# A post-LN attention and FFN kernel on eight cores: all keys projected ahead of the last two V steps, 46 row maxima taken in those steps, and the product copied by VectorE

**Profiler page.** How to read it: one execution, slowest core, us unless ns; L and a number is a source line. 1 busy time by engine, 2 the same in 40 slices (tenths; PEclk the granted TensorE clock), 3 DMA queues, 4 the chain that set the end, 5 groups by cost and what they waited for, 6 DMA issues and landing times.

```text
span 2371.7 us, 41127 instructions; the slowest of 8 cores (2347.9 to 2371.7 us)
## 1 busy us (share of the span) xinstructions
PE 2296.1 (97%) x15056; PEld 1163.2 (49%) x15056; DVE 987.7 (42%) x1416; ACT 828.8 (35%) x1425; POOL 346.5 (15%) x288
## 2 busy tenths in 40 slices
PE   6999999999999999999999989999999999999997
PEld 2444444444455555555555554444444444444443
DVE  2320000000999999999956652122222211111212
ACT  0001000000589999999989990000002100000011
POOL 3021111111200000000056850000001000000001
PEclk9888999999999999999999999999999999999999
DMA  9964976886595544445677775432229665222377
GB/s 144 156 96 65 147 98 93 109 113 90 94 117 69 69 63 63 63 61 87 108 135 249 267 232 189 153 94 76 76 76 292 202 211 165 84 76 76 129 224 259
DMA packets 152206, 306.58 MB, mean 129 GB/s; under 512 B 13264, under 2 KB 111568, under 8 KB 141904
## 3 DMA queue, kind: packets, MB, share of 16 engines
q0 software_dynamic: 102192, 102.84, 33.6%
q1 hardware_dynamic: 43632, 156.56, 21.2%
q10 hardware_dynamic: 6192, 44.57, 5.4%
HBM read 352.23 MB, written 79.69 MB: 182 GB/s over the span
## 4 chain that ended last, share of the span: by engine, by line
PE 87%; ACT 6%; DMA 3%; issue 3%; DVE 1%; POOL 0%; ACTq 0%; DVEq 0%; SPq 0%; POOLq 0%
PE acc L37 86%; DMA arena<-wkT 2%; ACT arena L1055 2%; ACT arena L528 1%; ACT arena L1041 1%; DMA arena<-wbb_d 1%; ACT arena L1073 1%; ACT arena L502 0%; ACT arena L510 0%; PE acc L801 0%; PE acc L399 0%; POOL arena L111 0%; POOL arena L104 0%; ACT arena L1061 0%; ACT arena L1067 0%
## 5 line engine op out<-in xcount | busy, mean ns | idle before, releaser
L37 PE MATMUL acc<-arena 128*128 128x512 bf16 (+2 forms) x13952 | 2268.3, 322 | 60.7 <-DMA arena<-wkT 20.5
L37 PEld LDWEIGHTS acc<-arena 128*128 128x128 bf16 x13952 | 1097.7, 98 | 1167.8 <-issue 217.7
L462 DVE TENSOR_REDUCE arena<-acc 128x1 f32<-128x1024 f32 x512 | 591.2, 1214 | 24.7 <-PE acc L37 22.3
L528 ACT ACTIVATE arena<-acc 128x512 bf16<-128x512 f32 x1024 | 547.7, 604 | 29.8 <-PE acc L37 16.2
L1112 ACT ACTIVATE arena<-arena,epsc 128x1 f32<-128x1 f32 x16 | 4.7, 294 | 868.8 <-DVE arena L1027 865.9
L1017 DVE TENSOR_TENSOR arena<-acc,arena 128x512 bf16<-128x512 f32 x96 | 65.6, 690 | 442.9 <-PE acc L37 442.7
L222 DVE TENSOR_TENSOR arena<-acc,arena 128x512 bf16<-128x512 f32 x32 | 21.8, 690 | 408.4 <-PE acc L37 408.4
L772 POOL TENSOR_SCALAR arena<-arena 128x2048 f32<-128x2048 bf16 x15 | 30.7, 2049 | 920.2 <-ACT arena L1118 897.7
L753 POOL TENSOR_TENSOR arena<-arena 128x1024 f32<-128x1024 f32 x64 | 149.1, 2364 | 37.1 <-DMA arena<-xrow 37.1
L111 POOL DMA_DIRECT2D arena<-xrot x96 | 71.7, 750 | 471.7 <-PE acc L37 460.8
L1012 DVE TENSOR_TENSOR acc<-acc,arena 128x512 f32<-128x512 f32 x32 | 22.1, 692 | 281.2 <-PE acc L37 281.2
(11 more groups left out here) (62 smaller groups left out, 430.3 us busy)
## 6 DMA issues: line engine op xcount, KB each, us to landing
arena<-wbb_d SPq DMA_DIRECT2D x176, 512.0 KB, 3.7
arena<-xrot POOLq DMA_DIRECT2D x96, 512.0 KB, 9.8
wbb_d<-wbT POOLq DMA_DIRECT2D x32, 1024.0 KB, 11.6
arena<-xrow SPq DMA_DIRECT2D x32, 1024.0 KB, 8.7
out<-arena ACTq DMA_DIRECT2D x30, 1024.0 KB, 10.1
x2T_d<-arena ACTq DMA_DIRECT2D x12, 1024.0 KB, 4.7
arena<-x2T_d SPq DMA_DIRECT2D x24, 512.0 KB, 6.3
arena<-c_bB SPq DMA_DIRECT2D x22, 256.0 KB, 5.0
```

What stands on the lines that cost most here:

```text
L37: return pe.matmul(o, l, r, start=st, stop=sp, skip_group_check=True)
L462: dve.reduce_max(a[:, m:m + 1], S[i % 2], AX.X, negate=True).then_inc(s_sr, 1)
L528: act.activation(probs[s % 6][:, k * 512:k * 512 + 512], R[r % NE], AF.Exp).then_inc(s_exp, 1)
```

**Old kernel.**

| | us |
|---|---|
| time before, median of 3 runs (2355.68 to 2357.43) | 2357.13 |
| profiled execution, its own time | 2373.21 |
| its span, slowest core (2347.9 to 2371.7 over the cores) | 2371.7 |
| TensorE busy | 2296.1 (97%) |
| VectorE busy | 987.7 (42%) |
| ScalarE busy | 828.8 (35%) |
| first early reduction of the maxima starts at | 591.5 |
| first exponential of attention starts at | 619.2 |
| last reduction of the maxima ends at | 1210.5 |

**Reference program.**

```python
qk = (x @ Wqk_w.T + Wqk_b).reshape(b, n, H, E, 2)          # H = 8, E = 64
q, k = transpose(qk[..., 0]), transpose(qk[..., 1])        # b, H, n, E
v = transpose((x @ Wv_w.T + Wv_b).reshape(b, n, H, E))
scores = einsum('bhqd,bhkd->bhqk', q, k)
attn = softmax(scores, axis=-1) / HEAD_DIM ** 0.5          # HEAD_DIM = 512
out = einsum('bhsl,bhlv->bhsv', attn, v)
x = layernorm(x + out_in_rows @ Wo_w.T + Wo_b)             # D = 4096
# FFN: x @ W_base.T + b_base + top-2 gated LoRA of 8 experts, rank 16
x = layernorm(x + ffn(x))
```

**Change tried.**

- Stage 1 takes its steps in another order: the four key and query steps, KV V KV V KV KV, then V V. All keys stand ten steps in instead of eleven. The waits for free banks are worked out from two lists in place of the hand-written cases.
- The slots for early scores cover the last two V steps: 18 scores by queries in the first of them, 28 in the second, and none behind it. The key copies, the ones and query loads that they need come earlier; the ones for four heads are written by GpSimd between its loads of x.
- In attention the scores by queries start 46 ahead and are spread evenly, 466 over 491 steps, so that the lead falls to 20; a third query buffer and four sets of maxima make room for it.
- The copy of a unit's product out of PSUM moves from ScalarE to VectorE, and the reduction of a unit's 16 maxima to 4 gets a place of its own in the order of VectorE. The first two products of a unit are made four steps late instead of three.

```diff
     STEPS = [("KQ", 512 * s) for s in range(4)]
-    for s in range(4):
-        STEPS += [("KV", T + 512 * s), ("V", 512 * s)]
+    STEPS += [("KV", T), ("V", 0), ("KV", T + 512), ("V", 512), ("KV", T + 1024), ("KV", T + 1536),
+              ("V", 1024), ("V", 1536)]
+    by_act = [0 if i < 2 or kind == "V" else 8 if kind == "KQ" else 4 for i, (kind, _) in enumerate(STEPS)]
+    by_dve = [0 if kind == "KQ" else 4 for kind, _ in STEPS]
...
+            if 90 <= n < 94:
+                ones(pool, n - 90)
...
     def tensor(pe, during_last):
         def free(i, o):
-            kind, s = STEPS[i][0], (i - 4) // 2
             if i == 2:
                 pe.wait_ge(s_evd, 56 + o + 1)
-            elif kind == "KQ":
-                pe.wait_ge(s_eva, 8 * (i - 3) + o + 1)
-            elif kind == "V":
-                pe.wait_ge(s_evv, 8 * s + (o - 4) + 1)
-            elif s == 0:
-                pe.wait_ge(s_eva, 8 + o + 1)
-            elif o < 4:
-                pe.wait_ge(s_eva, 16 + 4 * (s - 1) + o + 1)
+                return
+            before = max(b for b in range(i) if o >= 4 or STEPS[b][0] != "V")
+            if by_dve[before] and o >= 4:
+                pe.wait_ge(s_evv, sum(by_dve[:before]) + (o - 4) + 1)
             else:
-                pe.wait_ge(s_evv, 8 * (s - 1) + 4 + (o - 4) + 1)
+                pe.wait_ge(s_eva, sum(by_act[:before]) + o + 1)
...
-                    if n >= NX - 8:
-                        during_last(pe, g, o - 4)
+                    if n >= NX - 16:
+                        during_last(pe, 4 * (n - NX + 16) + o - 4)
...
-            if i == len(STEPS) - 1:
-                before_last(dve)
+            if i >= len(STEPS) - 2:
+                before_last(dve, i - len(STEPS) + 2)
...
-    racc = [K["f32"](O_MC + 520 + i * 32, 16) for i in range(2)]
-    qm = [B(O_RING + i * 512, 512) for i in range(2)]
+    racc = [K["f32"](O_MC + 520 + i * 32, 16) for i in range(4)]
+    qm = [B(O_RING, 512), B(O_RING + 512, 512), B(O_BV, 512)]
     qe = [B(O_RING + 1024 + i * 512, 512) for i in range(2)]
...
-    EARLY = 18
+    EARLY = (18, 28)
+    NEARLY = sum(EARLY)
+    LAST = NS - 1 - 16 - LEAD
...
     def late(kp):
-        return 3 if kp < 2 else 2
+        return 4 if kp < 2 else 2
 
     def due(s):
-        return min(NS, s + 1 + 16 + LEAD)
+        return min(NS, NEARLY - (-(s + 1) * (NS - NEARLY)) // (LAST + 1))
 
     def load_k(sp, h):
         b, hp = (h % 2) * 64, h // 2
         sp.wait_ge(K["q_eva"], 28 + hp + 1)
-        sp.wait_ge(K["q_mm"], 88 if h < 4 else 96)
+        sp.wait_ge(K["q_mm"], 80 if h < 4 else 96)
...
+    def for_maxima(u):
+        return qm[u % 2 if u < 4 else (u + 1) % 3]
...
-        for h in range(8):
+        for h in range(4):
+            load_k(sp, h)
+        sp.wait_ge(s_sf, 16)
+        load_q(sp, qm, d_qm, 2)
+        sp.wait_ge(s_sf, 32)
+        load_q(sp, qm, d_qm, 3)
+        for h in range(4, 8):
             load_k(sp, h)
         for u in range(NU):
             if u + 1 < NU:
                 if u > 0:
                     sp.wait_ge(s_rb, ring(16 * u - 1, 1) + 1)
                 load_q(sp, qe, d_qe, u + 1)
-            if u + 2 < NU:
-                sp.wait_ge(s_sf, 16 * u + 16)
-                load_q(sp, qm, d_qm, u + 2)
+            if u + 4 < NU:
+                sp.wait_ge(s_sf, 16 * u + 32)
+                sp.wait_ge(K["q_evv"], 32)
+                load_q(sp, qm, d_qm, u + 4)
...
+    def ones(pool, h):
+        pool.wait_ge(K["q_mm"], 80 if h < 4 else 96)
+        pool.memset(kTf[64:128, h * (NK // 2):h * (NK // 2) + NK // 2], ONES2).then_inc(s_one, 1)
+
     def gpsimd(pool):
         pool.wait_ge(K["q_ones"], 1)
-        for h in range(8):
-            pool.wait_ge(K["q_mm"], 88 if h < 4 else 96)
-            pool.memset(kTf[64:128, h * (NK // 2):h * (NK // 2) + NK // 2], ONES2).then_inc(s_one, 1)
+        for h in range(4, 8):
+            ones(pool, h)
...
-    def tensor_early(pe, g, r):
-        if 0 <= 4 * (g - 3) + r < EARLY:
-            score(pe, 4 * (g - 3) + r)
+    def tensor_early(pe, slot):
+        if 0 <= slot - 12 < EARLY[0]:
+            score(pe, slot - 12)
+        if 0 <= slot - 32 < EARLY[1]:
+            score(pe, EARLY[0] + slot - 32)
...
-        issued = EARLY
-        for i in range(EARLY, due(-1)):
-            score(pe, i)
-        issued = due(-1)
+        issued = NEARLY
         pe.wait_ge(K["q_evv"], 32)
         turn(0)
...
     def maximum(dve, i):
         u, m = i // 16, i % 16
-        a = racc[u % 2]
         if m == 0:
-            wait_pos(dve, s_mc, u - 1)
+            wait_pos(dve, s_mc, u - 3)
         dve.wait_ge(s_sf, i + 1)
-        dve.reduce_max(a[:, m:m + 1], S[i % 2], AX.X, negate=True).then_inc(s_sr, 1)
-        if m == 15:
-            dve.wait_ge(s_sr, i + 1)
-            if u == 0:
-                dve.wait_ge(s_zero, 6)
-            if u >= 2:
-                dve.wait_ge(s_rb, ring_turn(u - 2) + 1)
-            dve.tensor_reduce(by_tile(mcol[u % 2], 65)[:, :, 64:65], by_tile(a, 4), AX.X, ALU.min
-                              ).then_inc(s_mc, 1)
+        dve.reduce_max(racc[u % 4][:, m:m + 1], S[i % 2], AX.X, negate=True).then_inc(s_sr, 1)
+
+    def of_unit(dve, u):
+        dve.wait_ge(s_sr, 16 * u + 16)
+        if u == 0:
+            dve.wait_ge(s_zero, 6)
+        if u >= 2:
+            dve.wait_ge(s_rb, ring_turn(u - 2) + 1)
+        dve.tensor_reduce(by_tile(mcol[u % 2], 65)[:, :, 64:65], by_tile(racc[u % 4], 4), AX.X, ALU.min
+                          ).then_inc(s_mc, 1)
+
+    def copy_out(dve, u):
+        dve.wait_ge(s_av, 16 * u + 16)
+        wait_pos(dve, s_on, u)
+        dve.tensor_copy(by_tile(asb, 65), by_tile(A, 128)[:, :, 0:65]).then_inc(s_acp, 1)
...
+    def vector_early(dve, k):
+        for i in range(k * EARLY[0], EARLY[0] + k * EARLY[1]):
             maximum(dve, i)
 
     def vector(dve):
-        for i in range(EARLY, NS):
-            maximum(dve, i)
-            if i >= 39 and (i - 39) % 16 == 0:
-                inverse(dve, (i - 39) // 16)
-        for u in range((NS - 40) // 16 + 1, NU):
+        of_unit(dve, 0)
+        dve.wait_ge(K["q_evv"], 32)
+        dve.memset(qm[2][64:128, :], 0.0).then_inc(s_zero, 1)
+        done = 0
+        for s in range(NS):
+            for i in range(due(s - 1), due(s)):
+                maximum(dve, i)
+            if s % 16 == 11 and s + 5 < NS:
+                of_unit(dve, s // 16 + 1)
+            if s >= 18 and s % 16 == 2:
+                copy_out(dve, done)
+            if s >= 19 and s % 16 == 3:
+                inverse(dve, done)
+                done += 1
+        for u in range(done, NU):
+            copy_out(dve, u)
             inverse(dve, u)
...
-        def copy_out(u):
-            act.wait_ge(s_av, 16 * u + 16)
-            wait_pos(act, s_on, u)
-            act.activation(by_tile(asb, 65), by_tile(A, 128)[:, :, 0:65], AF.Copy).then_inc(s_acp, 1)
...
-            if s >= 16:
-                if s % 16 == 1:
-                    copy_out(s // 16 - 1)
-        copy_out(NU - 1)
```

More of the change, by code:

```diff
@@ L32 @@
 O_MC = O_BV + 1024
-ARENA = O_MC + 520 + 64
+ARENA = O_MC + 520 + 128
 def mm(pe, o, l, r, st, sp):
@@ L100, in sync, with gpsimd @@
         sp.dma_start(bvb, K["c_bvB"].ap()).then_inc(d_b, 16)
-    def gpsimd(pool):
+    def gpsimd(pool, ones):
         def load_w(dst, src, g, sem):
@@ L176, in tensor @@
                 for j in range(4):
-                    if n >= NX - 8:
-                        during_last(pe, g, j)
+                    if n >= NX - 16:
+                        during_last(pe, 4 * (n - NX + 16) + j)
                     for o in outs:
@@ L276, in stage_attn @@
     LEAD = 4
-    EARLY = 18
+    EARLY = (18, 28)
+    NEARLY = sum(EARLY)
+    LAST = NS - 1 - 16 - LEAD
     d_k = Ring(nc, "a_dk", 8)
-    d_qm = Ring(nc, "a_dqm", 2)
+    d_qm = Ring(nc, "a_dqm", 3)
     d_qe = Ring(nc, "a_dqe", 2)
@@ L315, in load_q @@
         b, hp = (h % 2) * 64, h // 2
-        sp.dma_start(dst[u % 2][0:64, :], qT[b:b + 64, hp * T + qg * 512:hp * T + qg * 512 + 512]
+        to = for_maxima(u) if dst is qm else dst[u % 2]
+        sp.dma_start(to[0:64, :], qT[b:b + 64, hp * T + qg * 512:hp * T + qg * 512 + 512]
                      ).then_inc(sems.sem(u), 16)
@@ L379, in score @@
                 pe.wait_ge(K["q_dc"], 16 * len(K["const_loads"]))
+            if u == 4:
+                pe.wait_ge(s_zero, 7)
             if u < 8:
@@ L384, in score @@
             col = h * NK + (m % 4) * 1024 + k * 512
-            t = mm(pe, S[i % 2][:, k * 512:k * 512 + 512], qm[u % 2][:, qc * 128:qc * 128 + 128],
+            t = mm(pe, S[i % 2][:, k * 512:k * 512 + 512], for_maxima(u)[:, qc * 128:qc * 128 + 128],
                    kTa[:, col:col + 512], True, True)
         t.then_inc(s_sf, 1)
-    def tensor_early(pe, g, r):
-        if 0 <= 4 * (g - 3) + r < EARLY:
-            score(pe, 4 * (g - 3) + r)
+    def tensor_early(pe, slot):
[3 more added lines that the diff above has]
```

(20 more changed lines are left out.)

**After the run.** The edit cost 0.73% of the run time.

The changed kernel takes 2374.14 us (median of 6 runs) beside 2357.28 us before, a ratio of 1.0073, 95% interval 1.0059 to 1.0086: 17 us slower, where about 7 us faster was forecast. The ratios here, and the differences in us told beside them, leave out the executions in which one die ran at a lower TensorE clock (one of the six here), while the medians hold every execution.

A forecast was written before the change was run, and what follows sets the result against it. TensorE was taken to bound the projection and VectorE attention. 12.0 us for early scores, less 1 us back and 18.4 us gained in attention, made -7.4 us, about 2350 us, 8 times in 10 between 2343 and 2360.

The forecast's parts named there:

- VectorE's 97% busy share: In attention, VectorE busy 97.08%, 18.55 us of a 19.1 us unit, was taken as the bound.
- 18.4 us in all: Attention gain: a unit falls to 18.5 us, 0.6 us less, over 30.7 units.
- 0.93 us of VectorE a unit: In attention, 15.2 maxima a unit instead of 16 were to take 0.93 us off VectorE.
- TensorE's need of a unit: In attention, about 17.2 us a unit and some transposes, so TensorE was held not to be the bound.
- The price itself: In the V steps, 28 more scores of two matmuls each add 12.0 us on TensorE, all on the path.
- busy 18.2 us in a unit: In attention, ScalarE's 95.17% busy share, expected to fall to 17.8 us without its 0.396 us copy.
- VectorE's relief: In attention, 0.93 us fewer maxima against 0.35 us for the copy, taking VectorE from 18.55 to 17.97 us a unit.
- The forecast's strongest case against itself: In attention, held-back products come in a burst of three; at 0.5 us idle a unit, gain only 3 us, about 2365 us.
- The delay of the first scores by key copies: Before attention, key copies sharing DMA engines with loads of x could delay the first scores by a few us.

**Why the prediction was wrong.**

**The place: VectorE was not the bound of attention.** The forecast took VectorE's 97% busy share for the pace of a unit (16 steps of 256 keys) and let every microsecond taken off it shorten the unit, 0.6 us a unit and 18.4 us in all. This was the step that failed. In the kernel before, TensorE never waited for VectorE between 720 and 1180 us; all its waits there, core 3 (for whom: us, times, longest; L528 and L510 are ScalarE's exponentials and one of its copies):

```profile
PE acc L37 <- ACT arena L510: 4.9, 12, 0.4
PE acc L37 <- ACT arena L528: 4.5, 25, 0.2
```

The chain of waits of that kernel from 640 to 1200 us has no piece of VectorE either. With 28 more maxima taken ahead of attention (46 instead of 18), and the copy and the first two products of a unit as before, VectorE's busy time fell from 74.0 to 70.0 us in a stretch of 76 us, and a unit went from 19.09 to 19.00 us; the 491 steps from the first exponential to the end of the maxima went from 587.7 to 585.9 us. The mean of a unit, 0.09 us over 30.7 units, makes 2.8 us. So 2 to 3 us came back, where the forecast's own working, 0.93 us of VectorE a unit, asks for 28 us without the copy.

**What sets a step.** The trace has TensorE's matmuls one after the other in the order of the program. An ordinary step lasts 1.110 us from exponential to exponential: four 512-wide matmuls, each 0.2154 us after the last, and the eight 65-wide ones, 0.245 us together, make 1.107 us. The forecast had 1.08 us, since it divided 139 matmuls in 12.46 us by the 12 of a step as if all were alike: the stretch (core 7, from 836.74 us) holds 96 of the narrow ones, those of 12 steps, and only 43 of the wide ones, those of under 11. So it put TensorE's need of a unit at 17.2 us and some transposes, when 16 steps of 1.110 us and about 0.33 us of transposes are 18.1 us. VectorE's maxima follow one another at 1.13 us; it falls 0.02 us behind in each ordinary step and catches up where TensorE pauses. The remaining 1 us of a unit is lost around the change of unit, in steps 13 to 15 and 0 to 5, where TensorE and ScalarE wait for each other through the three banks that hold the scores by keys (between 720 and 1180 us, core 3, TensorE 9.4 us for ScalarE, ScalarE 10.1 us for TensorE).

**What a score is worth there.** A step without a score by queries needs only 0.68 us of TensorE, but lasted 0.97 us where it had been 1.11 us with its score (steps 6 to 10 of a unit, core 3), since ScalarE starts an exponential every 0.48 us when they queue up and there are two in a step; the step behind it took 1.27 us instead of 1.19. By the 0.09 us that a unit lost with 0.8 scores fewer, about 0.1 us is gained for a score taken out, and 0.43 us is paid for it in a V step (a step of the projection that makes values only), where TensorE was 100% busy. With the copy on ScalarE and the new order of steps, 20 early scores made the kernel 3 us slower than the one before (2361.2 us), 46 of them 9 us (2367.5 us). That is the first half of the cause. The price itself, 28 times 0.428 us, was forecast rightly: attention began 10 to 13 us later.

**ScalarE was not near its limit either.** The forecast counted it as busy 18.2 us in a unit. An exponential is recorded as 0.597 us long, but when they queue up they start 0.48 us apart, so that 32 of them, the row and the copy need about 16.7 us. The Trainium skill ("Perfetto Trace Analysis", Optimizing Scalar/DVE Operations) says that part of an instruction's recorded latency overlaps with the next instruction; by the 0.48 and 0.597 us the trace agrees. The Trainium skill ("Perfetto Trace Analysis", Identifying the Most-Contended Engine) calls the busy share of VectorE and ScalarE a fair measure of how near they are to their limit. Here it isn't enough to name the bound: 97% was no bound. To take 0.4 us from ScalarE was to relieve an engine with slack over the unit: only step 1 of a unit, where the copy had stood, got 0.12 us shorter (1.24 to 1.12 us, with copy and deferral moved in the kernel before against the deferral alone).

**The copy moved to a worse place in an order.** The forecast set its duration (0.35 us, measured 0.42) against VectorE's relief, and gave nothing for when it is done, though the next unit's products write the same bank. On ScalarE it began 0.2 us after the unit's last product (the last 65-wide matmul from 890.38 to 890.58 us, the copy at 890.80 us). Core 3 before:

```profile
890.80 0.40 ACT L517 ACTIVATE arena<-acc 128x260 f32<-128x260 f32 x1
```

On VectorE it stands behind maxima: last product at about 845.04 us, then two reductions, and the copy at 847.21 us. The changed kernel, core 3:

```profile
841.44 5.85 DVE L477 TENSOR_REDUCE arena<-acc 128x1 f32<-128x1024 f32 x5 [1.24 <-PE acc L37]
847.21 0.42 DVE L491 COPY arena<-acc 128x260 f32<-128x260 f32 x1
847.54 1.21 DVE L477 TENSOR_REDUCE arena<-acc 128x1 f32<-128x1024 f32 x1
```

That is 2.2 us after the last product instead of 0.2. The products of the next unit have to be held back for it. With the first two products of a unit three steps late, as before, the changed kernel took 2391.9 us and TensorE waited 21.1 us for the copy between 720 and 1180 us (core 3); with four steps it waited 0.8 us for it and the kernel took 2374.1 us. But the deferral has its own price. Two steps run without any product, in which TensorE has time to spare behind ScalarE, and then, after a step with a single product, three steps' products come at once and ScalarE idles (0.86 us at 849.7 to 850.6 us, in the step that took 1.85 us on average on this core instead of 1.11). The deferral alone made the kernel before 4.7 us slower.

**And it stands in a row of maxima.** With the copy and the deferral alone on the kernel before, it took 2373.6 us, 16 us more, and a unit 19.59 us, 0.39 us more than with the deferral alone. TensorE did not wait for the copy there. But at the start of a unit VectorE's maxima stand back to back (855.00 to 858.49 us, then the copy), the copy moves the next one by 0.34 us, and TensorE waited for that one in nearly every unit. Core 3, VectorE's instructions, pieces of the chain, and a wait of TensorE from 720 to 1180 us (the chain between 840 and 862 us):

```profile
855.00 3.49 DVE L462 TENSOR_REDUCE arena<-acc 128x1 f32<-128x1024 f32 x3 [0.25 <-issue]
858.41 0.42 DVE L475 COPY arena<-acc 128x260 f32<-128x260 f32 x1
858.74 1.22 DVE L462 TENSOR_REDUCE arena<-acc 128x1 f32<-128x1024 f32 x1
```

```profile
858.41 0.42 DVE arena L475
858.83 1.14 DVE arena L462
859.97 0.14 issue
860.11 1.98 PE acc L37 x29
```

```profile
PE acc L37 <- DVE arena L462: 4.4, 23, 0.2
```

So VectorE, which doesn't bind a unit, is on the path in its first steps once the copy is there, and the 0.39 us are about the copy's own 0.42 us. How much of the cost is the copy's place and how much its load on VectorE is not shown: the copy at another place in VectorE's order was not tried. On top of the early scores the copy and the deferral cost 8 us (1.0073 against 1.0039). That they cost less there is in line with VectorE having 0.9 us a unit less to do, which no run isolates. This is the second half of the cause.

**The forecast's strongest case against itself** named the burst of products behind the deferral at 0.5 us of idle per unit and 2365 us. The place was right, and steps 0 to 5 of a unit grew by 0.32 us (6.99 to 7.31), though by the run with the deferral alone only 0.13 us of that is the deferral's. But it stood as a risk beside a gain of 18.4 us that wasn't there. The delay of the first scores by key copies did not come: up to the end of the last V step, from 560 to 605 us on core 3, TensorE was 45.00 us busy of 45.00.

**The sum as measured.** 46 early scores with the shrinking lead, copy and deferral as before: 9 us slower (2367.5 us against 2358.2). The copy on VectorE and the deferral on top: 8 us. Together 17 us. What stays open: a kernel in which only VectorE's reductions are shorter was not tried, so that the 1 us that a unit loses around its change is not divided between the three engines.

**What to carry to other kernels.**

A busy share of 97% doesn't name the bound when three engines hand work round through a few buffers: look whether the others ever wait for the suspected engine and whether it stands in the chain of waits (here neither, already before the change), and ask which wait would end last if it were faster. Work moved from a balanced stage into a stage where one engine is 100% busy is paid there in full and given back only down to the pace of the next engine. A small operation that releases a buffer is priced by when its engine comes to it and by what it pushes back there, not by its duration against the engine's mean slack; here the right engine was the one that came to it 0.2 us after its data, though it looked 95% busy.

**What the runs showed of the hardware.**

A wait of TensorE at the entry into attention had two prices. The kernel before idled there too, about 1.5 us of 5, and kept a granted clock of 1.00 in the next stretch (core 3):

```profile
595.00:600.00 5.00, 3.54 (x19) 1.42 (x17) 4.61 (x7) 1.36 (x3) 3.83 (x3) 1.00 0.58 108
600.00:605.00 5.00, 4.92 (x42) 2.29 (x43) 5.00 (x5) 4.43 (x10) 3.20 (x2) 1.00 1.04 233
```

Where TensorE had waited 3.1 us, in the kernel with 20 early scores, the clock of the next 5 us stood at 0.50, the lower of the two levels (1.2 GHz), and matmuls started 0.427 us apart instead of 0.215 us; where it had waited 9.3 us, in the kernel whose second unit's queries were loaded late, the clock was at 0.73, 0.50 and 0.74 in three stretches of 5 us. The Trainium skill ("TensorE: Matmul & The Clock Gate", What's actually happening) says that the throttled state is the default and activity releases it, which is in line with these rows.

TensorE also stood still where the trace shows no wait. With the 46 early scores and the copy on ScalarE, core 3 from 688 to 700 us (engine, line, waited for: us, times, longest), and the stretch from 695 us:

```profile
PE acc L37 <- issue: 4.0, 1, 4.0
```

```profile
695.00:700.00 5.00, 3.13 (x24) 1.71 (x25) 2.03 (x2) 1.09 (x2) 0.00 (x0) 0.79 1.03 95
```

Nothing that the profile records held TensorE for these 4.0 us; the DMA share stood at 1.03 to 1.05 there, much as in the other kernels read for it (0.82 to 1.09 in stretches of 20 us from 620 to 700 us), and the granted clock then fell to 0.79 in the stretch. Core 2 stood still for 2.8 us at about the same time, and its clock was 0.66 from 695 to 700 us. The kernel before has such a unit as well (21.47 us on core 3, 645 to 650 us with TensorE 3.26 of 5 us busy at a DMA share of 1.17), without a fall of the clock. That the DMA traffic is the cause is only a guess; no run was made for it.
